# Turning the next expert's slots inside the steps of w1 and w2, into a second buffer

## What was changed

Four things are altered. The turns of the next expert's slots move from between the output groups to behind steps 5, 7, 9 and 11. `dT` gets a second buffer, and consecutive experts alternate. The pieces of weights are split at steps 1, 3, 6, 8, 10 and 12 in place of 2, 3, 5, 7, 9 and 11. SyncE no longer waits for the end of the expert before it asks for the slots: it waits for the last turn out of the same buffer and for that expert's notes, so the pieces behind them are asked for when the ring has room. The first output group waits for all steps' hidden rows but the last.

```diff
--- before.py
+++ after.py
@@ -1202,13 +1202,13 @@
                 do(name, B, 0)
 
 
-PIECES = {2: ("w3", 0), 3: ("w3", 1), 5: ("w12", 0), 7: ("w12", 1), 9: ("w12", 2), 11: ("w12", 3)}
+PIECES = {1: ("w3", 0), 3: ("w3", 1), 6: ("w12", 0), 8: ("w12", 1), 10: ("w12", 2), 12: ("w12", 3)}
+TURN_AT = {5: 0, 7: 1, 9: 2, 11: 3}
 TURNED = [(d, *cols) for d in range(DC) for cols in ((0, 4 * P), (4 * P, CAP))]
 OUTS = [(0, 1), (2, 3), (4,)]
 Y_SEQ = [("T", 0, n) for n in range(len(TURNED))]
 for _ex in range(E):
-    Y_SEQ += [(kind, _ex + (kind == "T"), n) for kind, n in
-              (("T", 0), ("T", 1), ("O", 0), ("T", 2), ("O", 1), ("T", 3), ("O", 2)) if kind == "O" or _ex + 1 < E]
+    Y_SEQ += [("T", _ex + 1, n) for n in TURN_AT.values() if _ex + 1 < E] + [("O", _ex, n) for n in range(len(OUTS))]
 Y_USE = {u: k for k, u in enumerate(Y_SEQ)}
 RAW_SEQ = [("w12", 0, c) for c in range(RING)]
 for _ex in range(E):
@@ -1235,7 +1235,7 @@
         w3_hi = sb("w3_hi", [P, HC, D], F32R)
         w3_lo = sb("w3_lo", [P, HC, D], F32R)
         dx = sb("dx", [P, 2, NTE, DW])
-        dT = sb("dT", [P, 2, DC, CAP], F32R)
+        dT = sb("dT", [P, 2, 2, DC, CAP], F32R)
         hT = sb("hT", [P, 2, HC, CAP], F32R)
         sg = sb("sg", [P, 2, HS])
         hm = sb("hm", [P, NHM, HS])
@@ -1259,7 +1259,6 @@
         h_done = sem("h_done")
         h_hi_ready = sem("h_hi_ready")
         h_lo_ready = sem("h_lo_ready")
-        expert_done = sem("expert_done")
         notes_ready = sem("notes_ready")
         share_ready = sem("share_ready")
         gathered = sem("gathered")
@@ -1304,7 +1303,9 @@
             for ex in range(E):
                 if ex + 1 < E:
                     if ex:
-                        sp.wait_ge(expert_done, ex)
+                        bank, k = y_use("T", ex - 1, len(TURNED) - 1)
+                        sp.wait_ge(y_ready[bank], k)
+                        sp.wait_ge(share_ready, 2 * ex)
                     slots_in(ex + 1)
                 for _, piece in pieces(ex):
                     slot, _ = raw_use(piece)
@@ -1371,18 +1372,16 @@
                             for z, (x1, x2) in enumerate(PASSES):
                                 ins = mm(psH[:, r % 2, w, 0:HS],
                                          w12(x1, ex, w, a, slice(P * hc, P * (hc + 1))),
-                                         dT[:, x2, a, HS * s:HS * (s + 1)],
+                                         dT[:, ex % 2, x2, a, HS * s:HS * (s + 1)],
                                          start=a == 0 and z == 0, stop=a == DC - 1 and z == 2)
                     ins.then_inc(pair_ready, 1)
-                for kind, of, n in Y_SEQ[Y_USE["O", ex, 0] - 2 * (ex + 1 < E):Y_USE["O", ex, 2] + 1]:
-                    if kind == "T":
-                        turn(of, n)
-                        continue
+                    if r in TURN_AT and ex + 1 < E:
+                        turn(ex + 1, TURN_AT[r])
+                pe.wait_ge(w_lo_ready, RAW_USE["w3", ex, 1] + 1)
+                for n in range(len(OUTS)):
                     bank, k = y_use("O", ex, n)
                     pe.wait_ge(y_free[bank], k - 1)
-                    if n == 0:
-                        pe.wait_ge(h_lo_ready, STEPS * (ex + 1))
-                        pe.wait_ge(w_lo_ready, RAW_USE["w3", ex, 1] + 1)
+                    pe.wait_ge(h_lo_ready, STEPS * (ex + 1) - (P * (OUTS[n][-1] + 1) <= HS))
                     for m, t in enumerate(OUTS[n]):
                         for hc in range(HC):
                             for z, (x1, x2) in enumerate(PASSES):
@@ -1390,9 +1389,6 @@
                                          w3(x2, hc),
                                          start=hc == 0 and z == 0, stop=hc == HC - 1 and z == 2)
                     ins.then_inc(y_ready[bank], 1)
-                bank, k = y_use("O", ex, 2)
-                pe.wait_ge(y_ready[bank], k)
-                pe.sem_inc(expert_done, 1)
 
         @block.scalar
         def _(act):
@@ -1405,7 +1401,7 @@
                 d, a, e = TURNED[n]
                 bank, k = y_use("T", ex, n)
                 act.wait_ge(y_ready[bank], k)
-                nc.scalar.copy(dT[:, 0, d, a:e], psY[:, bank, 0:e - a]).then_inc(d_hi_ready, 1)
+                nc.scalar.copy(dT[:, ex % 2, 0, d, a:e], psY[:, bank, 0:e - a]).then_inc(d_hi_ready, 1)
 
             def hidden_round(ex, r):
                 hc, s = divmod(r, 2)
@@ -1422,15 +1418,14 @@
                     nc.scalar.activation(sg[:, r % 2], psH[:, r % 2, 0, 0:HS], ACT.Silu).then_inc(silu_done, 1)
                     if r:
                         hidden_round(ex, r - 1)
+                    if r in TURN_AT and ex + 1 < E:
+                        slots_round(ex + 1, TURN_AT[r])
                     for at, piece in pieces(ex):
                         if at == r:
                             if piece == ("w12", 1, 0):
                                 act.wait_ge(keep["out_begun"], 16 * B)
                             piece_round(piece)
                 hidden_round(ex, STEPS - 1)
-                if ex + 1 < E:
-                    for n in range(len(TURNED)):
-                        slots_round(ex + 1, n)
 
         @block.vector
         def _(dve):
@@ -1440,7 +1435,7 @@
                 d, a, e = TURNED[n]
                 bank, _ = y_use("T", ex, n)
                 dve.wait_ge(d_hi_ready, len(TURNED) * ex + n + 1)
-                v.tensor_tensor(dT[:, 1, d, a:e], psY[:, bank, 0:e - a], dT[:, 0, d, a:e].bitcast(F32),
+                v.tensor_tensor(dT[:, ex % 2, 1, d, a:e], psY[:, bank, 0:e - a], dT[:, ex % 2, 0, d, a:e].bitcast(F32),
                                 ALU.subtract).then_inc(y_free[bank], 1)
 
             def hidden_rest(ex, r):
@@ -1503,12 +1498,11 @@
                     for at, piece in pieces(ex):
                         if at == r - 1:
                             piece_rest(piece)
+                    if r - 1 in TURN_AT and ex + 1 < E:
+                        slots_rest(ex + 1, TURN_AT[r - 1])
                 hidden_rest(ex, STEPS - 1)
-                for kind, of, n in Y_SEQ[Y_USE["O", ex, 0] - 2 * (ex + 1 < E):Y_USE["O", ex, 2] + 1]:
-                    if kind == "T":
-                        slots_rest(of, n)
-                    else:
-                        outs(ex, n)
+                for n in range(len(OUTS)):
+                    outs(ex, n)
 
 
 def build(nc, io):
```

## What the kernel has to compute

```
T, D, H, E, TOPK = 4096, 256, 1024, 8, 2
capacity = int(T / E * 1.25)                       # 640 slots for each expert
...
disp = buf[:-1].reshape(E, capacity, d)            # tokens in their slots
h = silu(einsum('ecd,edh->ech', disp, W1)) * einsum('ecd,edh->ech', disp, W2)
out = einsum('ech,ehd->ecd', h, W3)
...                                                # each token takes its two experts' rows
y = (routing_w[:, :, None] * sel).sum(axis=1)
return x + gb * y
```

## Baseline

| | before |
|---|---|
| time, median of 3 runs | 1316.01 us (1305.73 to 1319.21) |
| the profiled execution: time, span | 1309.35 us, 1307.5 us |
| mean granted clock of TensorE | 0.933 |
| busy PE, DVE, ACT, POOL | 1078.8, 751.6, 596.7, 480.8 us |
| matmuls of w1 and w2 (line 1372) | 1536 |
| matmuls of w3 (line 1389) | 960 |
| transfers of weight pieces | 48 of 512 KB, 6.8 us from issue to landing (median) |

### One profiled run, no edit

The page is one execution under the profiler, slowest core; times in us unless marked ns, Lnnn a source line. Parts: engine busy times, 40 slices in busy tenths (PEclk is TensorE's granted clock), DMA queues, the critical chain, the costliest instruction groups (busy, mean ns, idle before and its releaser), DMA issues. The chain is left out here.

```text
span 1307.5 us, 19639 instructions
## 1 busy us (share of the span) xinstructions
PE 1078.8 (83%) x7084; PEld 673.3 (51%) x7084; DVE 751.6 (57%) x1655; ACT 596.7 (46%) x1163; POOL 480.8 (37%) x657
## 2 busy tenths in 40 slices
PE   5598898879998889898889894607888898898896
PEld 3243343326333235333335320506888898888896
DVE  4379786675786566795657850215463562553642
ACT  2206566554665554665546563105252351442531
POOL 3502265233456434366425355341213123033032
PEclk9789999999999899998989988757999999999998
DMA  9620213221224311233311212105145154153321
GB/s 291 204 94 26 60 60 115 64 56 37 75 91 143 96 55 39 74 110 105 101 44 48 79 55 67 62 6 158 21 138 144 23 150 124 36 158 75 116 41 21
DMA packets 83299, 113.05 MB, mean 86 GB/s; under 512 B 11769, under 2 KB 70276, under 8 KB 83204
## 3 DMA queue, kind: packets, MB, share of 16 engines
q1 hardware_dynamic: 69124, 83.33, 20.8%
q0 software_dynamic: 14080, 28.48, 8.6%
HBM read 77.51 MB, written 37.26 MB: 88 GB/s over the span
## 5 line engine op out<-in xcount | busy, mean ns | idle before, releaser
L794 DVE TENSOR_REDUCE mx<-psS 128x1 f32<-128x512 f32 (+3 forms) x608 | 379.3, 657 | 182.8 <-PE psS L1063 106.5
L675 ACT ACTIVATE ring<-psT 128x512 f32<-128x512 f32 (+1 forms) x608 | 333.1, 576 | 253.5 <-PE psT L1076 250.0
L1076 PE MATMUL psT<-stk 98*128 98x512 bf16 (+3 forms) x768 | 232.6, 339 | 31.4 <-ACT ring L675 16.4
L1060 PE MATMUL psS<-stk 96*128 96x512 bf16 (+3 forms) x768 | 240.3, 337 | 11.5 <-DVE mx L794 9.7
L1372 PE MATMUL psH<-dT,w_hi 128*128 128x320 f32 x1024 | 233.3, 313 | 15.0 <-DVE hm L1499 10.5
L607 POOL TENSOR_SCALAR_AFFINE_SELECT ring<-ring 128x128 f32<-128x128 f32 (+2 forms) x352 | 120.2, 356 | 236.7 <-ACT ring L675 229.1
L1372 PEld LDWEIGHTS psH<-dT,w_hi 128*128 128x128 f32 x1024 | 174.1, 190 | 20.4 <-DVE hm L1499 14.4
L1076 PEld LDWEIGHTS psT<-stk 98*128 98x128 bf16 x768 | 67.7, 98 | 220.2 <-ACT ring L675 143.3
L1095 PE MATMUL psO<-ring,va 128*17 128x512 f32 (+3 forms) x1536 | 167.2, 508 | 15.9 <-POOL ring L607 12.1
L1335 POOL DMA_INDIRECT out<-eo,place x40 | 62.4, 1561 | 292.6 <-DVEq L1487 252.5
L1372 PE MATMUL psH<-dT,w_lo 128*128 128x320 f32 x512 | 158.8, 310 | 0.0
(11 more groups left out here) (151 smaller groups left out, 1305.4 us busy)
## 6 DMA issues: line engine op xcount, KB each, us to landing
ring<-in_w SPq DMA_DIRECT2D x48, 512.0 KB, 6.8
scr<-parts POOLq DMA_DIRECT2D x16, 768.0 KB, 4.3
stk<-scr SPq DMA_DIRECT2D x64, 192.0 KB
stk<-scr SPq DMA_DIRECT2D x64, 128.0 KB
rsum<-rsums_d SPq DMA_DIRECT2D x64, 128.0 KB, 3.7
disp<-attnT SPq DMA_DIRECT2D x8, 660.0 KB
dx<-disp SPq DMA_DIRECT2D x8, 660.0 KB, 5.4
x_rows<-in_x SPq DMA_DIRECT2D x4, 1024.0 KB, 6.1
```

The lines of the kernel that those rows point to most:

```text
L675: nc.scalar.activation(prob[:, (u * UT + n) % NPROB, 0:w], psT[:, n % 2, 0:w], ACT.Exp, scale=DK ** -0.5).then_inc(exp_done, 1)
L794: v.tensor_reduce(mx[:, s, heads[0]:heads[0] + nh, i], psS[:, k % NS, 0:w * nh].rearrange("p (h w) -> p h w", h=nh), AX.X, ALU.max).then_i ...
L1060: ins = mm(out, stk[0:MROW, s, 0, h, P * i:P * (i + 1)], stk[0:MROW, s, 1, h, a:e], start=True, stop=not diag)
L1076: ins = mm(out, stk[:, s, 1, h, P * j:P * (j + 1)], stk[:, s, 0, h, a:e], start=True, stop=True)
```

## Expected

TensorE was taken as the bound, busy 44.51 of an expert's 51.00 us. Gains of 9.9 + 2.9 + 8.5 + 5 = 26 us, less 2 for VectorE and 2 for the clock, gave 22 us: 1294 us, range 1279 to 1308.

## Measured

New time over old: 0.9675, so faster.

| | before | after |
|---|---|---|
| time, median | 1316.28 us (1305.73 to 1319.21, 4 runs) | 1272.37 us (1270.49 to 1273.41, 4 runs) |
| the profiled execution: time, span | 1309.35, 1307.5 us | 1273.41, 1271.0 us |
| first turn to the end of the span (experts) | 889.4 to 1307.5: 418.1 us | 893.5 to 1271.0: 377.5 us |
| mean granted clock | 0.933 | 0.933 |

The ratio is 0.9675 with a 95% interval of 0.9647 to 0.9703: 43.9 us less, where 22 were forecast. The attention block in front is the same code; in the profiled execution of after it ended 4.1 us later, so the experts alone gained 40.6 us.

A forecast was written before the change was run, and what follows sets the result against it.

The forecast's parts named there:

- 9.9 us for `eo`: TensorE's waits between output groups: without turns there, groups alternate over two banks and find each free; 9.9 us removed.
- 2.9 for the own result: TensorE's wait at an expert's start for its own result goes with `expert_done`; 2.9 us removed.
- 8.5 of the 10.5 for `hm`: TensorE's waits behind late weight pieces: asked for an expert earlier, they are there; 8.5 us of 10.5 removed.
- 5 for `dT`: Wait ahead of the output group, which starts earlier: 0.7 us for each of seven experts, 5 us of 13.2.
- 4 us taken off for VectorE and the clock: Deductions from the 26 us gain: 2 us for denser VectorE splits in the steps, 2 us for lost clock.
- 2 us because a denser TensorE might lose clock: The busier stretch was granted 0.97 of the clock, the other 1.00, so denser TensorE may give back 2 us.
- strongest case for no gain: Over eight experts, denser matmuls bring the clock from 1.00 to 0.93; work grows about 27 us, ending at 1321 us.
- Denser splits on VectorE: VectorE's splits in the steps get denser with the turns there; 2 us taken off the gain.
- 2 us kept back for the first expert: Of the 10.5 us for `hm`, 2 us stay because the first expert's pieces come no earlier.
- The wait ahead of the first output group: Only part goes, as hidden rows are still split after the last step: 0.7 us for each of seven experts.

## Looking back

### Why the prediction was wrong

The direction held, and the waits that were to go went; the time, forecast as 1294 us with a range of 1279 to 1308, came out at 1272.37, and the gain at 43.9 us and not 22.

**The main cause.** The gain has two parts of nearly equal size. Moving the turns out of the output groups, with the second `dT` and the earlier start of the first group but the weights still asked for late, took the kernel from 1317.3 to 1292.5 us; asking for slots and weights early, with the turns left in place, took it to 1290.95. In the profiled executions the experts lost 17.4 and 20.6 us by them, and 40.6 us (418.1 to 377.5) by both. The first part removes the waits of TensorE for `eo` and shortens the one ahead of the first output group from 2.2 to 1.5 us. The second removes ScalarE's waits for weight pieces (17.9 us, now none), behind which TensorE waited for `hm` (10.5 us, now none), and TensorE's wait for its own result (2.9 us). The new steps of the weight splits were in neither run and were not measured alone.

**The step that failed: the listed waits were taken for the whole price of the gaps.** The prediction added 9.9 us for `eo`, 2.9 for the own result, 8.5 of the 10.5 for `hm` and 5 for `dT`: 26 us. As a sum of waits this was close: TensorE's idle time over six whole expert periods fell by 26.1 us, and over all the experts its listed waits fell by 29.1. But the six periods became 36.6 us shorter. The other 10.5 us were booked as busy time, 272.0 us before and 261.5 after, with the same number of instructions. Some 7.0 of them lie next to the gaps, where a matmul is not overlapped with its neighbour (it lasts 0.3 us, and in a dense stretch the next one starts after 0.147), and some 3.1 in two falls of the clock: around one listed wait of 1.85 us the starts lay 2.12 us further apart than in a dense stretch. The price of a gap is read from the distance between starts, not from the idle column. Over all the experts this term, put at nothing, came to 11.5 us; with 2.8 us more of waits than the 26.3 summed, and 4 us taken off for VectorE and the clock that were not lost, it leads from the 22 us forecast to within 0.3 of the 40.6 measured there. This bears out what the Trainium skill says in Trainium Kernel Development and Optimization, section Performance Expectations, that matmul busy time is a bad measure of how close a kernel is to its limit, because matmuls are pipelined.

**The clock was put on the wrong side.** The prediction took off 2 us because a denser TensorE might lose clock, and its strongest case for no gain, 1321 us, was that same effect at a clock of 0.93. The runs show the reverse: the period granted 0.97 was not the busier one by work; its busy time was longer because the clock had fallen. The falls go with the gaps. In the first profile of before the clock was at 1.2 GHz for 3.4 us twice in the experts, within 1.3 us of the end of a 2.2 us wait; after the change it stayed at 2.4 GHz from 903.9 to 1265.7 us. In all eight profiles, of six kernels, the clock fell 16 times between the first expert's steps and the last matmul, each time within 1.5 us of the end of a wait of TensorE of 1.9 to 2.9 us: 14 times at the 41 waits of 2.1 to 2.2 us ahead of a first output group, twice at a late weight piece, and never at the 16 waits of 1.5 us there. Two runs changed the gap alone. With the changed kernel's first output group made to wait for all 16 steps, the wait ahead of it grew from 1.5 to 2.2 us, the clock fell behind four of eight such waits, and the time rose by 11.5 us, of which the longer wait explains 5.0 and the falls, in its profile, 4.8. So in the changed kernel the earlier start of that group is worth 11.5 us, a large part of what the turns brought together with it. With 18 extra matmuls put into that gap of the kernel before, the clock fell behind none of the seven filled gaps, and the time went from 1317.3 to 1311.7 us (ratio 0.9966, 0.9936 to 0.9996); in its profile, though, the experts were no shorter (417.9 us against 418.1), as other waits had grown by 2.6 us. What a fall costs a whole execution is therefore known less well than where it comes. The Trainium skill describes the pattern in TensorE: Matmul & The Clock Gate, section HAM oscillation — how this bites in real kernels: bursts of matmuls with waits between them are sent back to the half clock again and again. The trace agrees in the pattern, but here waits of 2.2 us, shorter than those of the page's example, were enough at some of them.

**Denser splits on VectorE: 2 us taken off, nothing lost.** In the changed kernel TensorE has no wait for `hm` at all. VectorE's 25 us of work fit into 45 us as they did into 51.

**2 us kept back for the first expert** were not needed either: the 10.5 us of waits for `hm`, of which they were kept back, held no wait of the first expert, and from its first step to the next expert's it went from 50.8 to 47.6 us in the profiles.

**The wait ahead of the first output group** was sized right: 0.7 us for each expert were forecast, and it fell from 2.2 to 1.5. What was missed is that the shorter wait also keeps the clock up.

**What the first profile did not show.** The profiled execution of before took 1309.35 us and its median 1316.28; after the change they are 1273.41 and 1272.37. So 8 of the 43.9 us are not in the profiles: 7 because executions of before were mostly longer than the profiled one, and 1 because the profiled one of after was longer than its median. Two more profiles of it took 1306.35 and 1307.40 us, with experts of 418.0 us both times, and so did not catch a long one. The longer executions go with a lower granted clock (0.934 at 1307.0 us, 0.918 at 1328.3), and filling the gap took 5.6 us off the median, halved the spread (21.2 us over 17 runs, 10.5 over 12) and left no link between clock and time (correlation 0.06 in place of -0.80); that falls of the clock make up these 7 us is likely, but not shown.

### What to carry to other kernels

Where a pipelined engine sets the time, price a gap by the distance between the starts on either side of it, less the distance in a dense stretch, and compare the busy time of a period with the best period: in this kernel the list of waits held 26 of 37 us. Ask for a transfer when its buffer comes free, not when a stage ends: one wait of the issuing queue for the end of the stage pushed six transfers together behind it, which landed in 8.0 us (median) and not 4.0, and the late ones held up TensorE through ScalarE and VectorE. And a gap that looks too short to matter can cost a second time through the clock, so shorten the longest one first.

### What the runs showed of the hardware

- The granted clock fell to 1.2 GHz for 3.4 us at 14 of 41 waits of TensorE of 2.1 to 2.2 us in six profiles (four of eight in the changed kernel with its first output group held back, 1.2 us lost for each fall), and at none of 16 waits of 1.5 us at the same place in two profiles.
- Matmuls whose result nobody reads made a kernel slightly faster: 18 of them in each of seven gaps of the kernel before, 1317.3 to 1311.7 us (ratio 0.9966, 0.9936 to 0.9996).
- A 512 KB weight piece landed in 8.0 us (median) when six were asked for behind an expert's end, within 13 to 22 us, and in 4.0 us when the ring's room alone paced them, with nothing else changed.
- Three profiled executions of the kernel before spent 418.1, 418.0 and 418.0 us in the experts with two, two and four falls of the clock; the waits for late pieces were 10.5, 12.2 and 7.9 us.
